# Experts' up projection in a top-2 mixture-of-experts kernel: tokens stationary, weights moving in 512 columns, gated product turned by TensorE

**Profile.** One profiled execution on the slowest core, in us unless ns is written; L12 is line 12 of the kernel. 1 busy time (PEld: TensorE's weight loads), 2 busy tenths in 40 slices (PEclk: granted clock), 3 DMA queues, 4 the chain that ended last, 5 costly groups with the idle time before them and its releaser, 6 DMA issues.

```text
span 343.6 us, 6770 instructions
## 1 busy us (share of the span) xinstructions
PE 270.4 (79%) x1697; PEld 210.4 (61%) x1698; DVE 248.3 (72%) x790; ACT 197.2 (57%) x413; POOL 214.7 (62%) x227
## 2 busy tenths in 40 slices
PE   0686798998969879985949635699999999999700
PEld 0233365574836648563735422499999999999700
DVE  3069989999889997898824847166666666666794
ACT  2546496787866666675534312376666666767200
POOL 5205256447767778787687677436666666666680
PEclk9999699999989996997876965999999999999955
DMA  7920000001110111011011213333333333333776
GB/s 269 442 62 1 1 2 0 31 4 46 40 38 31 32 46 47 32 39 54 26 39 54 70 42 109 94 85 93 95 88 87 91 92 86 84 98 92 257 252 238
DMA packets 22406, 29.08 MB, mean 85 GB/s; under 512 B 4317, under 2 KB 15583, under 8 KB 22128
## 3 DMA queue, kind: packets, MB, share of 16 engines
q1 hardware_dynamic: 14832, 13.45, 13.4%
q0 software_dynamic: 4352, 8.47, 7.5%
q10 hardware_dynamic: 3200, 6.90, 5.3%
HBM read 15.09 MB, written 12.14 MB: 79 GB/s over the span
## 4 chain that ended last, share of the span: by engine, by line
issue 27%; DVE 24%; POOL 18%; PE 9%; DMA 4%; SPq 3%; DVEq 1%; ACT 1%; POOLq 0%
POOL res_d L441 11%; DVE st L825 4%; POOL rows_d L416 3%; PE p_f L726 2%; PE p_up L714 2%; DVE rden L886 2%; DVE den L876 2%; DMA o_all<-res_d 2%; DVE num L880 2%; DVE xm L930 2%; DVE mv L832 2%; DVE spots L974 1%; DMA res_d<-yo,result_row 1%; PE p_r L752 1%; POOL rs L365 1%
## 5 line engine op out<-in xcount | busy, mean ns | idle before, releaser
L441 POOL DMA_INDIRECT res_d<-yo,result_row x72 | 71.1, 987 | 39.3 <-issue 29.5
L416 POOL DMA_INDIRECT rows_d<-rows,pos x64 | 67.1, 1048 | 22.6 <-issue 22.3
L799 PE MATMUL p_up<-xgT,w_up 128*128 128x128 f32 x576 | 70.2, 275 | 0.0
L799 PEld LDWEIGHTS p_up<-xgT,w_up 128*128 128x128 f32 x576 | 67.2, 192 | 0.0
L1056 DVE SCALAR_TENSOR_TENSOR gate_h<-th,p_up 128x512 f32<-128x512 f32 x36 | 24.7, 687 | 40.3 <-ACT th L603 40.3
L618 ACT ACTIVATE w_up<-w_exp 128x512 f32 x72 | 41.3, 622 | 11.7 <-issue 10.9
L714 PE MATMUL p_up<-ysum,w_sb 128*128 128x512 f32 x64 | 38.3, 709 | 4.8 <-POOL ysum L395 4.8
L603 ACT ACTIVATE th<-p_up 128x512 f32<-128x512 f32 x36 | 21.5, 597 | 28.0 <-PE p_up L799 28.0
L726 PEld LDWEIGHTS p_f<-wfv_half,kk 128*128 128x128 f32 x256 | 32.2, 199 | 5.3 <-issue 4.9
L726 PE MATMUL p_f<-wfv_half,kk 128*128 128x128 f32 x256 | 33.1, 283 | 0.0
L886 DVE RECIPROCAL rden<-den 128x512 f32<-128x512 f32 x8 | 26.7, 3343 | 0.0
(11 more groups left out here) (153 smaller groups left out, 549.1 us busy)
## 6 DMA issues: line engine op xcount, KB each, us to landing
xg<-rows_d SPq DMA_DIRECT2D x72, 65.0 KB, 1.9
o_all<-res_d SPq DMA_DIRECT2D x16, 256.0 KB, 5.6
w_exp<-experts ACTq DMA_DIRECT2D x1, 3072.0 KB, 17.0
x_all<-x SPq DMA_DIRECT2D x10, 256.0 KB, 2.3
out<-x_all ACTq DMA_DIRECT2D x8, 256.0 KB, 2.4
x_all<-x SPq DMA_DIRECT2D x1, 1536.0 KB, 16.8
res_d<-yo,result_row POOLq DMA_INDIRECT x72
rows_d<-rows,pos POOLq DMA_INDIRECT x64, 2.4
```

What stands on the lines that cost most here:

```text
L416: pool.indirect_dma_start(out=rows_d[:, :], out_offset=bass.IndirectOffsetOnAxis(ap=row, axis=0), in_=rows_of[is_last(c)][:, t, k, :], in_ ...
L441: pool.indirect_dma_start(out=res_d[:, :], out_offset=bass.IndirectOffsetOnAxis(ap=row, axis=0), in_=yo[u][:, n, :], in_offset=None, bound ...
L799: mm = pe.matmul(p_up[u % 2][:, n, h * P:(h + 1) * P], w_up[u % 2][:, n, h * P:(h + 1) * P], xgT[u % 2][:, n, :], start=True, stop=True)
```

**Timings so far.**

| what | value |
|---|---|
| time, median of 3 (lowest to highest) | 348.21 us (347.29 to 348.53) |
| the profiled execution's own time | 345.72 us |
| its span in the profile | 343.6 us |
| TensorE matmul busy | 270.4 us, 79% |
| VectorE busy | 248.3 us, 72% |
| ScalarE busy | 197.2 us, 57% |
| GpSimd busy | 214.7 us, 62% |

**Reference program.**

```python
scores = jnp.einsum('btd,ed->bte', x, gate_w)
topk_scores, topk_idx = jax.lax.top_k(scores, 2)
topk_probs = jax.nn.softmax(topk_scores, axis=-1)
...
h12 = jnp.einsum('btd,ehd->bteh', x, w12)        # D=128 -> 2H=512
h1, h2 = (h12[..., :H], h12[..., H:])
hidden = jax.nn.silu(h1) * h2                    # H=256
expert_out = jnp.einsum('bteh,edh->bted', hidden, w3)
y = jnp.sum(total_probs[..., None] * expert_out, axis=-2)
```

**Modification.** The up projection takes the turned rows as stationary operand and reads the expert's 512 weight columns from `w_exp` as moving operand, at an offset held in registers; the copies to `w_up` go. The product then has tokens on the partitions, so `hid` does as well: TensorE turns it (`turn_hidden`, four transposes to a pair), ScalarE copies it to SBUF (`turned_hidden`), and `down` comes one turn later. The probability is now multiplied into `hid` by VectorE in two operations, and ScalarE takes the down product out of PSUM with the factor 0.5 (`halve`). The row numbers are copied ahead of the gate, and the loads of rows wait for `hid_ready`.

```diff
-            def expert_weights(q, _, u):
-                act.load(loaded, slot_w[0:1, bass.ds(q * 2, 2)])
-                for n in range(2):
-                    first_col = act.snap(loaded[n], min_val=0, max_val=(E - 1) * EW)
-                    act.activation(w_up[u % 2][:, n, :], w_exp[:, bass.ds(first_col, 2 * H)], ACT.Copy)
...
-            rounds(act, [(turned_rows, -1), (tanh, 0), (next_expert_weights, -2)], 1)
+            def turned_hidden(q, _, u):
+                after(act, "hid_T", q + 1)
+                after(act, "down_done", q - 1)
+                act.activation(hidT[u % 2][:, :, :, :].rearrange("p n j m -> p (n j m)"), p_tok[:, :], ACT.Copy)\
+                    .then_inc(S["hidT_ready"], 1)
+            def halve(q, _, u):
+                after(act, "down_done", q + 1)
+                act.activation(yo[u][:, :, :].rearrange("p n d -> p (n d)"), (p_r, p_f)[u % 2][:, 0:2 * D],
+                               ACT.Copy, scale=0.5).then_inc(S["yo_ready"], 1)
+            rounds(act, [(turned_rows, -1), (tanh, 0), (turned_hidden, 1), (halve, 2)], 1)
...
             def up(q, _, u):
+                first_col = first_cols(q)
                 after(pe, "xgT_ready", q + 1)
                 for n in range(2):
-                    for h in range(2 * H // P):
-                        mm = pe.matmul(p_up[u % 2][:, n, h * P:(h + 1) * P], w_up[u % 2][:, n, h * P:(h + 1) * P],
-                                       xgT[u % 2][:, n, :], start=True, stop=True)
+                    mm = pe.matmul(p_up[u % 2][:, n, :], xgT[u % 2][:, n, :], w_exp[:, bass.ds(first_col[n], 2 * H)],
+                                   start=True, stop=True)
                 mm.then_inc(S["up_done"], 1)
+            def turn_hidden(q, _, u):
+                after(pe, "hid_ready", q + 1)
+                after(pe, "hidT_ready", q)
+                for n in range(2):
+                    for j in range(2):
+                        i = n * 2 + j
+                        mm = pe.transpose(p_tok[:, i * P:(i + 1) * P], hid[u % 2][:, n, j, :], ident[:, :])
+                mm.then_inc(S["hid_T"], 1)
...
-            rounds(pe, [(turn_rows, -1), (up, 0), (down, 1)], 1)
+            rounds(pe, [(turn_rows, -1), (up, 0), (turn_hidden, 1), (down, 2)], 1)
...
-                dve.tensor_tensor(hid[u % 2][:, :, :, :].rearrange("p n j m -> p n (j m)"), gate_h[:, :, :],
-                                  p_up[u % 2][:, :, H:2 * H], ALU.mult).then_inc(S["hid_ready"], 1)
+                after(dve, "hid_T", q - 1)
                 for n in range(2):
-                    last = dve.tensor_scalar(yo[u][:, n, :], (p_r, p_f)[u % 2][:, n * D:(n + 1) * D],
-                                             xg[u][:, n, D + 1:D + 2], 0.5, ALU.mult, ALU.mult)
-                last.then_inc(S["yo_ready"], 1)
-            rounds(dve, [(gate_hidden, 0), (weigh, 1)], 2)
+                    last = dve.scalar_tensor_tensor(out=hid[u % 2][:, n, :, :].rearrange("p j m -> p (j m)"),
+                                                    in0=gate_h[:, n, :], scalar=xg[u][:, n, D + 1:D + 2],
+                                                    in1=p_up[u % 2][:, n, H:2 * H], op0=ALU.mult, op1=ALU.mult)
+                last.then_inc(S["hid_ready"], 1)
+            rounds(dve, [(gate_hidden, 0)], 2)
```

More of the change, by code:

```diff
@@ L121, in build @@
         xgT = [sb(f"xgT{n}", [P, 2, P]) for n in range(2)]
-        w_up = [sb(f"w_up{n}", [P, 2, 2 * H]) for n in range(2)]
         th = sb("th", [P, 2, H]); gate_h = sb("gate_h", [P, 2, H])
         hid = [sb(f"hid{n}", [P, 2, H // P, P]) for n in range(2)]
+        hidT = [sb(f"hidT{n}", [P, 2, H // P, P]) for n in range(2)]
         yo = [sb(f"yo{n}", [P, 2, D]) for n in range(BUFS)]
@@ L150, in build @@
         z1_wait_taken y1_wait_taken experts_in
-        xg_T xgT_ready up_done tanh_ready gate_h_ready hid_ready down_done
+        xg_T xgT_ready up_done tanh_ready gate_h_ready row_ready hid_ready hid_T hidT_ready down_done
         yo_ready""".split() + [f"o_in{k}_{c}" for k in range(TOPK) for c in range(CHUNKS)]\
@@ L292, in load @@
                     sp.wait_ge(S["late_rows"], 2)
-                after(sp, "yo_ready", q - BUFS + 1)
+                after(sp, "hid_ready", q - BUFS + 1)
                 for n in range(2):
@@ L436, in scatter @@
             def scatter(q, r, u):
+                after(pool, "row_ready", q + 1)
                 after(pool, "yo_ready", q + 1)
@@ L593, in _ @@
             fill_pads(act, range(1, E, 2))
-            loaded = [act.alloc_register(f"first_col{n}") for n in range(2)]
-            act.wait_ge(S["table_w"], 1)
-            act.wait_ge(S["experts_in"], 16)
             def tanh(q, _, u):
@@ L782, in _, with first_cols @@
             loaded = [pe.alloc_register(f"first_col{n}") for n in range(2)]
+            def first_cols(q):
+                pe.load(loaded, slot_w[0:1, bass.ds(q * 2, 2)])
+                return [pe.snap(value, min_val=0, max_val=(E - 1) * EW) for value in loaded]
             def turn_rows(q, r, u):
@@ L792, in up @@
             def up(q, _, u):
+                first_col = first_cols(q)
                 after(pe, "xgT_ready", q + 1)
                 for n in range(2):
-                    for h in range(2 * H // P):
-                        mm = pe.matmul(p_up[u % 2][:, n, h * P:(h + 1) * P], w_up[u % 2][:, n, h * P:(h + 1) * P],
-                                       xgT[u % 2][:, n, :], start=True, stop=True)
+                    mm = pe.matmul(p_up[u % 2][:, n, :], xgT[u % 2][:, n, :], w_exp[:, bass.ds(first_col[n], 2 * H)],
+                                   start=True, stop=True)
                 mm.then_inc(S["up_done"], 1)
+            def turn_hidden(q, _, u):
[6 more added lines that the diff above has]
+                mm.then_inc(S["hid_T"], 1)
             def down(q, _, u):
-                pe.load(loaded, slot_w[0:1, bass.ds(q * 2, 2)])
-                first_col = [pe.snap(value, min_val=0, max_val=(E - 1) * EW) for value in loaded]
-                after(pe, "hid_ready", q + 1)
+                first_col = first_cols(q)
+                after(pe, "hidT_ready", q + 1)
                 after(pe, "yo_ready", q - 1)
@@ L810, in down @@
                     for j in range(2):
-                        mm = pe.matmul((p_r, p_f)[u % 2][:, n * D:(n + 1) * D], hid[u % 2][:, n, j, :],
+                        mm = pe.matmul((p_r, p_f)[u % 2][:, n * D:(n + 1) * D], hidT[u % 2][:, n, j, :],
                                        w_exp[:, bass.ds(first_col[n] + (2 * H + j * D), D)],
@@ L1050, in _, with gate_hidden @@
                 .then_inc(S["table_used"], 1)
-            def gate_hidden(q, _, u):
+            def gate_hidden(q, r, u):
+                after(dve, f"xg_loaded{u}", r * 32 + 32)
+                after(dve, f"scattered{u}", r * 32)
+                dve.tensor_copy(result_row[u][:, :].rearrange("p (n o) -> p n o", o=1),
+                                xg[u][:, :, D:D + 1].bitcast(U32)).then_inc(S["row_ready"], 1)
                 after(dve, "tanh_ready", q + 1)
@@ L1058, in gate_hidden @@
                 after(dve, "gate_h_ready", q + 1)
-                after(dve, "down_done", q - 1)
-                dve.tensor_tensor(hid[u % 2][:, :, :, :].rearrange("p n j m -> p n (j m)"), gate_h[:, :, :],
-                                  p_up[u % 2][:, :, H:2 * H], ALU.mult).then_inc(S["hid_ready"], 1)
[L1063 to L1068, removed]
-                for n in range(2):
-                    last = dve.tensor_scalar(yo[u][:, n, :], (p_r, p_f)[u % 2][:, n * D:(n + 1) * D],
-                                             xg[u][:, n, D + 1:D + 2], 0.5, ALU.mult, ALU.mult)
-                last.then_inc(S["yo_ready"], 1)
-            rounds(dve, [(gate_hidden, 0), (weigh, 1)], 2)
+                after(dve, "hid_T", q - 1)
+                for n in range(2):
+                    last = dve.scalar_tensor_tensor(out=hid[u % 2][:, n, :, :].rearrange("p j m -> p (j m)"),
[3 more added lines that the diff above has]
+            rounds(dve, [(gate_hidden, 0)], 2)
             dve.wait_ge(S["x3_kept"], 16 * CHUNKS)
```

**Effect.** New time over old: 1.053, so slower.

| what | before | after |
|---|---|---|
| time, median (lowest to highest) | 348.37 us (346.92 to 350.36, 10 runs) | 366.51 us (365.82 to 368.17, 9 runs) |
| ratio, 95% interval | | 1.053 [1.050, 1.056] |
| the profiled execution's own time | 345.72 us | 366.54 us |
| its span | 343.6 us | 364.8 us |
| one turn of TensorE, up(3) to up(34), divided by 31 | 2.898 us | 3.423 us |

The change makes the kernel 18.1 us slower. The turn is measured in the timeline from the start of up(3) to the start of up(34): 227.95 to 317.80 us before, 231.32 to 337.43 after (two rows of the kernel before, two of the kernel after). Counting starts is safer than reading busy time, as will be seen.

The account below looks back on a forecast made before the run. The prediction took TensorE to bound the expert stage: 348.2 us, plus 13 for 33 longer turns, plus 2 for the later down, gave 363 us, range 357 to 369; slower by over 0.5% had 0.93.

Parts of the forecast that it names:

- TensorE is full and bounds the stage: Expert stage, 250 to 270 us: TensorE busy 20.00 of 20 us at granted clock 1.00; one pair's turn takes 2.90 us.
- 6 us or more free: Same window, 250 to 270 us: VectorE, ScalarE and GpSimd each have at least this much idle time.
- The rival, that GpSimd's two scatters hold the turn at 2.90 us: Expert stage: TensorE has slack for the transposes, turn stays 2.90, kernel takes 349 us; given little, within 0.5%: 0.04.
- Up gets hardly shorter, 1.72 for 1.78 us: Up projection in each turn: two matmuls of 512 columns are four records, 1.72 us instead of 1.78 for 16 records.
- Four transposes cost 0.45 us: TensorE in each turn: four added transposes, 0.11 us each as those of turn_rows, 0.45 together.
- Copies and weigh taken off ScalarE and VectorE give nothing back: Expert stage: weight copies were on ScalarE, weigh's work on VectorE; neither bounds the stage, so no gain.
- A turn of 3.29 us, 13 us in 33 turns: TensorE's turn: 0.22 + 1.72 + 0.45 + 0.90 = 3.29 us, 0.39 more; 33 x 0.39 = 13.
- The bubble at the second register read in each turn: TensorE in each turn: a possible bubble at this read would add up to 5 us to the kernel.
- About 2 us more for the later down and the first turns: Down one turn later adds most of a turn at the end, about 2 us net of latency-bound first turns.

**Why the prediction was right, and which term was too small.**

The main cause: in the expert stage TensorE is the only limit, and the change puts four transposes a pair on it, 0.44 us in a turn of 2.90. Added alone to the kernel before, they made the turn 3.335 us and the time 361.4 instead of 348.1 us. The second cause is the register read that now stands directly ahead of up: with the same offsets read one step earlier the changed kernel took 361.0 us instead of 366.5.

Point by point:

- *TensorE is full and bounds the stage.* Right, shown from both sides: transposes added to the kernel before cost their whole length, and with the new up alone (no transposes, constant offsets) the turn fell to 2.828 us. The prediction's "6 us or more free" is 5.9 for ScalarE, which changes nothing. The rival, that GpSimd's two scatters hold the turn at 2.90 us and TensorE has hidden slack, falls by both.
- *Up gets hardly shorter, 1.72 for 1.78 us.* Right: with the new up alone the turn was 0.07 us shorter than before. A stationary operand of 128 columns or a moving one of 512, the products take the same columns through the array. The Trainium skill, "TensorE: Matmul & The Clock Gate", section "Wait — 56ns, not 53.3ns?", puts the spacing of matmuls at full clock at N / 2.4 GHz and about 2.5 ns; at four passes for a float32 product ("FP8 and Floating Point Precision", section "TensorE Precision Notes") a product's two records would by estimate take 0.223 us at 128 columns and 0.863 at 512. The traces agree: 0.89 us for four products of 128, 0.86 from one product of 512 to the next.
- *Four transposes cost 0.45 us.* Right: 0.44.
- *Copies and weigh taken off ScalarE and VectorE give nothing back.* Right for the turn: 0.07 us is what the records of up explain by themselves. The new up alone was 4.5 us faster than the kernel before, and 33 turns explain 2.3 of them; where the rest comes from wasn't tried.
- *A turn of 3.29 us, 13 us in 33 turns.* This is the term that was too small. The records do add up to 3.27 us, which the kernel reached with constant offsets (361.2 us) and with the earlier read, but as changed it took 3.423. The prediction named the bubble at the second register read in each turn, "up to 5" us, with no row behind the figure, and left it out of its sum. It measured 0.15 us a turn, 5.0 in 33, and 5.3 to 5.5 us in the time.
- *About 2 us more for the later down and the first turns.* The size isn't contradicted, the place is: by the medians 1.5 us are left outside the turns (18.1 less 16.6), but the prediction put the loss at the end, and in the profiled executions it arises at the start. There the first scatter came 5.4 us later. The rows of the second pair were turned 0.7 us later in that execution (220.11 against 219.40); 0.8 us more passed until the first up (1.08 after that turn's start against 0.28), which is the uncovered register read; the first up at granted clock 0.50 took 1.6 us more than the second; and the remaining 2.3 are left for the transposes, their copy and the step more through the pipeline. The end gave 0.8 back. That makes 4.6 us instead of 1.5; most of the difference is the 2.6 us by which the profiled execution of the kernel before lay under its median.

In whole kernels, each run less the kernel before beside it: the new up alone was 4.5 us faster; constant offsets with the transposes 13.1 us slower, so transposes, their copy and one more step cost 17.6, of which 13.3 are the transposes alone, as added to the kernel before; the read makes up the rest to 18.1, which is 5.0. Each of these differences to the kernel before is known to 1.5 to 2 us. Without the transposes the read cost about 7: the kernel was then 2.9 us slower than before with it and 4.5 faster without it. Whether it really costs more there isn't shown, as 5 and 7 lie within these bounds of each other and the turn fell by 0.17 us in one case and 0.15 in the other. The profiled executions of the two kernels differ by 20.8 us and their spans by 21.2, as that of the kernel before was 2.6 us under its median; the terms read from the trace (5.4, 16.6 and 0.8 given back) add up to the 21.2.

**What to carry to other kernels.**

Where TensorE alone bounds a stage, count the columns that pass through it: swapping the stationary and the moving operand leaves them nearly alone, and a layout that then has to be turned back cost more here than fewer, wider matmuls brought. Ask also what goes directly ahead of a short stretch of work in an engine's order: in this kernel a register read of 0.55 us was free behind long matmuls and cost 1.5% of the time behind short ones. Measure a turn from start to start, since a modelled busy time of 19.75 in 20 us covered a loss of 0.15 us in 3.4.

**What the runs showed of the hardware.**

- The read of two registers from SBUF took 0.54 to 0.63 us on TensorE's sequencer (19 reads between 230 and 262 us). The Trainium skill, "DMA: Bandwidth & Descriptors", section "Latency and other measured facts", has about 600 ns as the floor of `tensor_load`; this trace comes near it but lies below, with 0.546 us in the median.
- Ten records of 128 columns, 1.1 us of work, didn't reliably cover that read: the sequencer reached it 0.23 us after the first of the ten had started in one turn and about 0.7 us after in another. Whether the jump of the loop or the register-addressed matmuls of down delay it wasn't tried.
- A float32 transpose of 128 x 128 took one record, 0.11 us, a float32 product of 128 columns two, 0.22 us.
- The granted clock fell to 0.50 in the first up of the changed kernel, after TensorE had stood still for 2.27 and 1.20 us ahead of rows that arrived late, and for 0.64 us ahead of up. It fell there in three more profiled kernels, where the two waits for rows were 2.44 and 1.00 us (no transposes), 2.05 and 1.23 (no transposes, constant offsets) and 2.39 and 0.83 (offsets read one step earlier). It stayed at 1.00 in the kernel before, which had waited 1.92 and 1.37 us, in the same with the transposes added (2.04 and 1.19) and with constant offsets alone (1.53 and 1.21). What decides between the two is left open. With three more warm-up products it stayed at 1.00, and the stretch from the first load of rows to the first scatter took 15.35 us instead of 16.84, but no gain showed in the median time.
